# One image block of a vision tower: the transpose of the quantised values issued before two score products on TensorE

## The diff under test

On TensorE's instruction stream the turn (transpose) of the quantised values of image `g`, four transposes with their waits, is issued directly behind the turn of the next tokens; the fifth score of image `a` and the third transposed score of image `b` are issued behind it and not ahead of it. No other engine's instructions change.

```diff
                     turn(MISC[2], xn_in, f.slot % NX, (DA, 2 * DB)).then_inc(xt_done, 1)
-                if has_a:
-                    score(a, 4)
-                if has_b:
-                    score_t(b, 2)
                 if has_g:
                     pe.wait_ge(quant_done, g.count(2, 2))
                     if has_e:
                         pe.wait_ge(h1_done, e.count(1, 1))
                     elif has_k:
                         pe.wait_ge(qxt_done, k.count(1, 1))
                     turn(MISC[0], qx, g.two, (DC, DC)).then_inc(qt_done, 1)
+                if has_a:
+                    score(a, 4)
+                if has_b:
+                    score_t(b, 2)
                 if has_c:
```

## The computation

```python
h = _L0_tok_ref(x, L0_tok_W, L0_tok_b)                       # (128, 196, 192)
h = concatenate([broadcast(cls_tok), h], axis=1)             # (128, 197, 192)
h = h + _L0_attn_ref(_layernorm(h), Wq, Wk, Wv, Wo, anchor_w, anchors, lam)
h = h + _L0_ffn_ref(_layernorm(h), weight_t, bias)

# attention: 6 heads of 32
scores = einsum('bhqd,bhkd->bhqk', q, k) * scale + (lam * anchor_sim)[..., None]
attn = softmax(scores); out = einsum('bhqk,bhkd->bhqd', attn, v) @ Wo.T

# feed-forward
x_int8 = clip(round(x / 0.02), -128, 127).astype(int8)
out = (x_int8 @ weight_t).astype(float32) * 0.0002 + bias
```

## Where the time went without the edit

| | before |
|---|---|
| median of 3 runs | 1737.6 us (1737.4 to 1737.8) |
| profiled execution: time | 1740.11 us |
| profiled execution: span | 1738.4 us |
| mean granted TensorE clock | 0.982 of full speed |
| PE busy | 1649.2 us (95%) |
| DVE busy | 1471.8 us (85%) |
| ACT busy | 759.3 us (44%) |
| POOL busy | 924.5 us (53%) |

### One profiled run, no edit

How to read it: one execution, slowest core, us unless ns; L and a number is a source line. 1 busy time by engine, 2 the same in 40 slices (tenths; PEclk the granted TensorE clock), 3 DMA queues, 4 the chain that set the end, 5 groups by cost and what they waited for, 6 DMA issues and landing times.

```text
span 1738.4 us, 53263 instructions
## 1 busy us (share of the span) xinstructions
PE 1649.2 (95%) x16368; PEld 1500.8 (86%) x16368; DVE 1471.8 (85%) x3906; ACT 759.3 (44%) x1751; POOL 924.5 (53%) x1911
## 2 busy tenths in 40 slices
PE   4999999996599999999999999999999999999996
PEld 4999999995588888888888888888888888888884
DVE  7888888895388888888888888888888888888885
ACT  2000000001255555655556565555656555565653
POOL 3353443536056555555655565565556555555555
PEclk9999999997699999999999999999999999999998
DMA  9899989973787778877788777878787777877761
GB/s 300 269 306 298 322 283 307 325 250 131 114 141 154 143 137 149 147 150 144 139 147 150 146 142 146 147 148 150 134 150 150 146 143 142 147 148 148 139 122 33
DMA packets 214814, 303.66 MB, mean 175 GB/s; under 512 B 47584, under 2 KB 203667, under 8 KB 204644
## 3 DMA queue, kind: packets, MB, share of 16 engines
q1 hardware_dynamic: 204718, 228.10, 65.4%
q10 hardware_dynamic: 6054, 38.54, 7.5%
q0 software_dynamic: 3984, 36.28, 5.4%
HBM read 126.54 MB, written 58.29 MB: 106 GB/s over the span
## 4 chain that ended last, share of the span: by engine, by line
PE 46%; DVE 8%; POOL 8%; issue 7%; DMA 3%; SPq 2%; ACT 0%; POOLq 0%; DVEq 0%; ACTq 0%
PE bank L841 8%; PE o_bank L897 7%; PE bank L887 6%; PE bank L873 6%; PE bank L850 4%; PE bank L862 4%; PE o_bank L822 2%; POOL ln L163 2%; DMA k_st<-qk_lo 2%; DVE neg_max L1135 2%; POOL qx L1309 2%; PE o_bank L925 2%; PE o_bank L916 2%; PE bank L822 2%; PE bank L972 2%
## 5 line engine op out<-in xcount | busy, mean ns | idle before, releaser
L1058 ACT ACTIVATE probs<-bank 99x396 f32<-99x396 f32 x768 | 381.8, 497 | 218.8 <-PE bank L887 218.5
L1276 POOL TENSOR_TENSOR key_sum<-probs 99x396 f32<-99x396 f32 x256 | 227.5, 889 | 438.5 <-ACT probs L1058 289.6
L1135 DVE TENSOR_REDUCE neg_max<-bank 99x2 f32<-99x394 f32 x768 | 419.7, 561 | 25.7 <-PE bank L873 21.8
L340 PE MATMUL bank<-e_t,xt 128*128 128x192 f32 x2352 | 388.0, 329 | 25.4 <-DVE xt L448 21.7
L340 PEld LDWEIGHTS bank<-e_t,xt 128*128 128x128 f32 x2352 | 386.4, 192 | 26.6 <-DVE xt L448 26.4
L873 PE MATMUL bank<-k_st,q_st 96*99 96x198 f32 x1536 | 275.0, 274 | 17.8 <-DMA k_st<-qk_lo 11.6
L887 PE MATMUL bank<-q_st,k_st 99*99 99x198 f32 x1536 | 280.9, 264 | 6.9 <-DMA q_st<-max_rows 4.1
L448 DVE STREAM_TRANSPOSE xt<-x_t 128x256 f32<-128x256 f32 x588 | 215.0, 416 | 45.0 <-PE bank L340 43.5
L887 PEld LDWEIGHTS bank<-q_st,k_st 99*99 99x99 f32 x1536 | 207.9, 166 | 51.7 <-issue 44.3
L873 PEld LDWEIGHTS bank<-k_st,q_st 96*99 96x99 f32 x1536 | 192.7, 167 | 34.4 <-issue 13.5
L897 PE MATMUL o_bank<-probs,vals 99*32 99x198 f32 (+1 forms) x3072 | 197.1, 335 | 0.0
(11 more groups left out here) (134 smaller groups left out, 3589.4 us busy)
## 6 DMA issues: line engine op xcount, KB each, us to landing
x_t<-in_x_dram SPq DMA_DIRECT2D x26, 1344.0 KB, 20.5
x_t<-in_x_dram ACTq DMA_DIRECT2D x26, 1344.0 KB, 22.0
q_st<-qk_hi SPq DMA_DIRECT2D x128, 198.0 KB, 4.3
k_st<-qk_hi SPq DMA_DIRECT2D x128, 198.0 KB, 4.5
xn_in<-xn_scratch SPq DMA_DIRECT2D x128, 148.5 KB
h_in<-h_scratch SPq DMA_DIRECT2D x128, 148.5 KB
h_scratch<-h_t POOLq DMA_DIRECT2D x13, 1344.0 KB, 17.7
xn_scratch<-xn_t POOLq DMA_DIRECT2D x13, 1344.0 KB, 8.0
```

The costliest lines, as they stand in the source:

```text
L340: last = pe.matmul(token_bank(p)[:, 0:D], xt[:, p, c // 3, c % 3, :], e_t[:, row_kind(t), col, c // 3, c % 3, :], start=c == 0, stop=c == 5)
L1058: nc.scalar.activation(probs[:, n.two, h, :, :], wide(T_BANK, TC), ACT.Exp).then_inc(exp_done, 1)
L1135: nc.vector.tensor_reduce(out=neg_max[:, n.two, :, h], in_=wide(S_BANK[h % 2], TC)[:, :, 0:NTOK], axis=AX_X, op=ALU.max, negate=True).then ...
L1276: nc.gpsimd.tensor_tensor(key_sum[:, b.two, heads, :], probs[:, b.two, heads, 0, :], probs[:, b.two, heads, 1, :], ALU.add).then_inc(pool_ ...
```

## Timing with the edit

The edit cost 0.77% of the run time.

The kernel became slower: 1752.5 us (1749.76 to 1753.42, 4 runs) against 1737.7 us of the kernel before (4 runs). The ratio worked out from the runs is 1.0077 with a 95% interval of 1.0065 to 1.0089; the two medians divide to 1.0085, which lies inside it. The span of the profiled execution grew from 1738.4 to 1750.2 us. The page of the changed kernel: span, busy time by engine, and the chain that ended last by engine.

What follows compares the result with a forecast made beforehand. The prediction took TensorE, busy 95% of the span, to bound the attention stage. With 0 removed, 0.2 + 0.15 = 0.35 us per pair times 64 pairs made 22 us, less a few for slack: 1758 us, range 1739 to 1775.

Steps and rivals of the forecast that it cites:

- the step it looked at: Timeline step of the kernel before: fifth score at 901.27, h1 ending 901.59, moved turn then expected at about 901.6.
- the old gap: TensorE's idle 0.3 before the turn of the attention; predicted used up, with that turn at about 902.45, not 902.38.
- the late exponential: ScalarE's third exponential, predicted to end near 903.1 behind its later transposed score, costing the fourth transposed score about 0.2.
- the 0.2 us of the step that it looked at: First term of the sum: loss per pair of images in the step shown, with late maximum and late exponential.
- the late maximum: VectorE's fifth maximum, predicted about 0.2 late in the step shown; the last two maxima and their split follow it.
- The 0.15 us of the next step: Second term: fifth maximum on the chain at 912.21, estimated 0.15 late, as h1 is early and only order delays the score.
- a few for slack: Unspecified few us taken off the 22 us for slack that other waits hold, giving 1758 us.
- The way in which it could have become faster: Attention's turn follows at once, late maximum absorbed, gap of 0.3 won every second image: 19 us, 1718 us; faster 0.12.

## Looking back

### Why the prediction had the direction right and the size somewhat too large

**The main cause.** The kernel lost 14.8 us by the medians (1752.5 against 1737.7 us; ratio from the runs 1.0077) because the fifth score was pushed behind the turn of the quantised values. With the fifth score alone put back ahead of that turn the kernel took 1741.8 us beside 1741.4 us of the kernel before (ratio 1.0003, 0.9992 to 1.0014), though the transposed score was still late. With the transposed score alone put back, which pushes the fifth score further, it took 1776.8 us beside the same 1741.4 (ratio 1.0205).

**How that costs time.** VectorE takes the fifth maximum directly behind the attention's normalisation. In the kernel before the score was ready in time: it started 0.29 behind the next tokens' turn and lasts 0.41, so it was there at 0.70, and the maximum started at 1.04 on average because VectorE was not free earlier. That is 0.34 us of slack on average. It is not the same in each image. Long and short images alternate (10.31 and 9.31 us, as the projection to queries and keys has more products in every second one), and in the short ones the maximum started at 0.94, which leaves 0.24 us. The change adds the wait for h1 and the turn's own time (0.34 from start to start where nothing is waited for) ahead of the score, which then starts at 0.69 and ends at about 1.10. The maximum starts at 1.13. In one step of the changed kernel:

```profile
904.44 0.52 PE L822 MATMUL bank<-ident,qx 99*96 99x99 f32 x4
904.74 0.41 PE L873 MATMUL bank<-k_st,q_st 96*99 96x198 f32 x2
```

VectorE's maximum in that step started at 905.19, and the records give it 0.16 us of waiting for this score.

Most of the loss does not need the wait for h1. In the short images h1 is early, the moved turn starts 0.34 behind the next tokens' turn as if nothing were waited for, and the turn's own time alone is more than the slack of 0.24: the maximum starts at 1.07 instead of 0.94 and the image has 9.45 us instead of 9.31. The long images, in which it mostly waits for h1, went from 10.31 to 10.36 us. With the fifth score alone put back both are as before (10.29 and 9.32 us). The wait alone costs nothing: with only the wait for h1 moved ahead of the scores the kernel took 1740.4 us beside 1739.5. A delay of 0.29 us without the moved turn costs next to nothing: with only the two scores changed over it took 1741.2 us beside 1739.5 (ratio 1.0007, 0.9998 to 1.0016), the maximum of the short images 0.03 later. When the score was pushed further beyond the slack, the time followed: in the changed kernel, in the one with only the transposed score put back and in the one with the two scores changed over behind the moved turn, the maximum is later by 0.09, 0.34 and 0.38 us, and the image longer by 0.094, 0.286 and 0.337 us.

The Trainium skill, "TensorE: Matmul & The Clock Gate", section "Step-by-step: what each phase is for", says that only weight loads are pulled ahead and that the matmuls themselves stay in program order. By that rule a wait of one turn holds every score written behind it, and the trace agrees: the fifth score, whose operands lay ready, starts at 904.74, 0.30 behind the turn that had waited for h1.

**Point by point.**

- The prediction let the moved turn start when h1 is done, 0.6 behind the next tokens' turn in the step it looked at, and not wait in the next step. The kind of wait was right, its size was not: in the records the moved turn starts 0.44 behind the next tokens' turn in most long images and 0.34 in the short ones, where 0.34 is the distance without a wait. The prediction left h1 where it had been, ending 0.6 behind that turn; in the changed kernel it ends 0.30 behind it in most of the long images. So the fifth score came 0.40 us later on average, and not 0.7.
- It let the turn of the attention start 0.07 later in that step, with the old gap used up and an equal new wait opened ahead of the moved turn. The gap is used up, but the new wait is shorter than the gap was: the stretch from the next tokens' turn to the attention's turn has 1.144 instead of 1.183 us, and in the long images 1.20 instead of 1.29.
- It let the fifth maximum start 0.2 and 0.15 late. Right as to the mechanism, and the waits shown in two steps are 0.16 and about 0.13 (there the maximum starts 0.60 behind the start of the normalisation instead of 0.47). From the start of the next tokens' turn the mean delay is only 0.09, because the normalisation itself came 0.08 earlier. The way on from there, over the split of the maxima to TensorE, does not show in the changed kernel, where the stretch up to the turn of the maxima is shorter than before (1.089 against 1.128 us); it does with only the transposed score put back (1.455).
- It let the fourth transposed score lose 0.2 us to the late exponential. Measured 0.23 in each image. But the wait for the exponential has no net cost. With the fifth score put back, the wait is still 0.22 per image, and the image is 9.812 us long against 9.817 before. TensorE had lost the same time elsewhere: about 0.10 ahead of the attention's turn, 0.04 ahead of the turn of the maxima and 0.09 from there to the feed-forward product, part of it ahead of the third score. I read this as a stall that lets VectorE catch up, so that these waits are gone; h1 then ends 0.20 behind the next tokens' turn and not 0.32. No run takes that apart from the rest.
- The term of the sum that was mis-sized is the 0.2 us of the step that it looked at, a long image: there the late maximum and the late exponential were priced in full and nothing was given back. Measured 0.05. The 0.15 us of the next step, a short image, in which only the order delays the score, was measured at 0.14.
- The sum was 0.35 us per pair of images, 22 us less a few for slack, so 1758 us. Measured was 2 x 0.094 = 0.19 us per pair, 12.0 us by the records and 14.8 us by the medians. The "few" should have been seven to ten.
- The way in which it could have become faster, the gap ahead of the attention's turn won without a price, is what the kernel with only the fifth score put back tried. It won the gap (1.084 instead of 1.183 us in that stretch, so 0.10 per image; the gap of 0.3 was there in 20 of 61 images and not in every second) and lost it again to the exponential. Its end is no change.

**Where the 0.099 us per image lie** between the changed kernel and the one with the fifth score put back ahead of the turn: 0.060 in the stretch up to the attention's turn, as the fifth score there fills the time in which the moved turn would wait for h1; 0.009 and -0.002 in the next two; 0.033 from the turn of the maxima to the feed-forward product. In a short image of the changed kernel (at 919 us) the third score starts 0.26 behind the product ahead of it and not 0.19, which I read as the wait for the first maximum of a VectorE that runs late; in the kernel before this distance is as long (0.27 to 0.31 in two of three short images). The start-to-start distances give this split; no kernel isolates its two larger parts, as the wait for h1 can't be taken from the moved turn without another bank, and that was not tried.

What stays open is how much of the loss would remain if the exponential were on time and the fifth score as late as in the changed kernel: the two kernels that bring the exponential forward also push the fifth score back. That the late exponential costs nothing is shown only with the fifth score on time. It can cost when it is later still: with the third transposed score behind the attention's turn too, one run took 1810.2 us beside 1741.4.

### What to carry to other kernels

When an engine with an in-order queue serves several others, price a reordering by the slack of each consumer, in each kind of step and not on average. The score that VectorE was not yet ready to take could move by 0.29 us for next to nothing, while 0.40 us cost 0.8% and 0.64 us cost 2%. The new wait that is largest in the profile after need not be the cause, since it can stand in the place of older waits; put back one moved part at a time and compare the length of a whole period, not single waits. Two changes that are each free, here a moved wait and a changed order, do not show that a move which brings a wait and a delay together is free: it cost time here because its delay was beyond the slack.

### What the runs showed that was not expected

The late fifth score was far more costly than its delay seemed to allow. With only the transposed score put back ahead of the moved turn, 1749 to 1756 us had been expected in case the late fifth score was the cause, and 1776.8 us was measured: the fifth score comes 0.25 us later than in the changed kernel, and nothing ahead of the turn of the maxima hides it (1.455 instead of 1.089 us up to that turn). And a TensorE stall of 0.22 us in each of 128 images, 28 us in all, changed the time by nothing that could be measured: with the fifth score alone put back the kernel took 1741.8 us beside 1741.4.
